# A four-layer transformer block: inputs normalised by GpSimd, weighed heads drained by ScalarE, new orders of the outer stages

### What does this kernel compute?

```python
def layer_norm(x, w, b):
    mu = jnp.mean(x, axis=-1, keepdims=True)
    var = jnp.mean(jnp.square(x - mu), axis=-1, keepdims=True)
    return (x - mu) * jax.lax.rsqrt(var + EPS) * w + b

def attend(q, k, v, mask):                      # 16 heads
    p = jax.nn.softmax(masked(q @ k.T * scale, mask), axis=-1)
    return p @ v

# layer 0: x += attend(ln(x) @ q_w, ctx @ k_w, ctx @ v_w) @ cproj_w;  x += gelu(ln(x) @ fc_w) @ proj_w
# layer 1: queries from x, keys and values from [ctx, x]; x1 = attend(...) @ out_w + x
#          x = x + gelu(rmsnorm(x1) @ mlp_w1) @ mlp_w2
# layer 2, heads of 128, twice: h = ln(x); keys and values from ctx plus one key bias_k, value bias_v per head
#          x += softmax([h K, h bias_k] / sqrt(128)) [V, bias_v] @ wo;   then an MLP (M2)
# layer 3: self attention (L3s, causal mask), cross attention to ctx (L3c), MLP; masks are soft:
#          scores = scores * mask - 10000.0 * (1.0 - mask)
```

### What does the change do?

- The normalised inputs (`xn`) of the outer stages move from VectorE to GpSimd (`XN_ON`); those of layer 1's output (`L1 out`), which open stage B, and those between the two attentions of stage B (`next_xn`) move to ScalarE, as x * rstd + nb, where GpSimd makes nb = -mean * rstd.
- The weighed heads of 16 (`heads`) are drained by ScalarE in both outer stages (`HEADS_ON`), where VectorE did it.
- ScalarE runs a small exponential first (`warm`), and waits for the turned columns and for the parity-masked key biases only where it first uses them; VectorE makes the latter behind the first statistics.
- In stage B the clamp of the maximum at zero and the subtraction become one VectorE operation on the scores' negative (`bshifted`), with scale -1 in the exponential; the own term is clamped at 1 in the sum.
- Both outer stages share one set of small tiles, and `value_weights` waits for the last weighing of stage A.
- Both orders are new lists; the PSUM bank that ends each projection's step is chosen anew with them.

```diff
@@ -51,6 +51,14 @@
 PIECE = WEIGHT_COLS // (NP_ - 2)
 
 
+def xn_on(name, of):
+    return "ACT" if of == "out" else XN_ON[name]
+
+
+def xn_signal(name, of):
+    return "xn_act" if xn_on(name, of) == "ACT" else "xn_pool"
+
+
 def earlier(of, things, n=1):
 
     at = things.index(of) - n
@@ -63,6 +71,9 @@
 BANKS = {("q", 0): (0, 1), ("k", 0): (2, 3), ("q", 1): (6, 7), ("k", 1): (4, 5)}
 
 AHEAD = (2, 3, 4)
+
+XN_ON = {"L0": "POOL", "L1": "POOL", "M2": "POOL", "L3s": "POOL", "L3c": "POOL"}
+HEADS_ON = {"A": "ACT", "C": "ACT"}
 
 LO_ON_POOL = {(2, 0), (2, 1), (2, 2)}
 KEY_BIASES = {"L0": ("L0_k_b", 0), "L1": ("L1_k_b", 0), "L3s": ("L3_b_qkv", 2), "L3c": ("L3_b_kv", 0)}
...
@@ -335,79 +348,79 @@
-    stats L0 in 0 0, ctx 0 1, stats L0 in 0 1, xn L0 in 0 0, xn L0 in 0 1, stats L0 in 1 0, stats L0 in 1 1, turn_in L0 in 0 0, xn L0 in 1 0, k L0 0 0 2,
-    stats L0 in 2 0, q L0 0 1, xn L0 in 1 1, ctx 2 7, xn L0 in 2 0, stats L0 in 3 0, scores 0, minima 0, turn_in L0 in 1 5, ctx 1 7, exp 0 0, exp 0 1,
...
+    stats L0 in 0 0, ctx 0 7, xn L0 in 0 0, k L0 0 0 3, stats L0 in 0 1, ctx 1 4, xn L0 in 0 1, turn_in L0 in 0 2, stats L0 in 1 0, ctx 2 3,
+    stats L0 in 2 0, stats L0 in 1 1, xn L0 in 1 0, stats L0 in 2 1, xn L0 in 1 1, xn L0 in 2 0, q L0 0 5, stats L0 in 3 0, xn L0 in 2 1,
+    residual L0 attn 0, ctx 3 4, stats L0 in 3 1, scores 0, xn L0 in 3 0, minima 0, turn_in L0 in 1 5, k L0 1 0 4, scores 1, exp 0 0, even 0 0,
...
@@ -483,7 +496,8 @@
                 pe.wait_ge(s["down_added"].sem, s["down_added"].at(("L0", k, SB - 1)))
                 features(event, m.x(k), z, "ACT")
             else:
-                pe.wait_ge(s["xn_made"].sem, s["xn_made"].at((name, of, k, SB - 1)))
+                on = xn_signal(name, of)
+                pe.wait_ge(s[on].sem, s[on].at((name, of, k, SB - 1)))
                 features(event, part.xn[k], z, "ACT")
 
         def queries(name, k, z):
@@ -816,16 +830,6 @@
                 i = dve.tensor_scalar(ve, var, 1e-5, None, ALU.add)
             i.then_inc(s["ve_made"].sem, s["ve_made"].mark(event))
 
-        def normalise(name, of, k, b):
-            event = (name, of, k, b)
-            rstd = part.rstd[k][:, b:b + 1]
-            dve.wait_ge(s["rstd_made"].sem, s["rstd_made"].at(event))
-            if (name, of) == ("L1", "mlp"):
-                i = dve.tensor_scalar(part.xn[k][:, b, :], part.xb[k][:, b, :], rstd, None, ALU.mult)
-            else:
-                i = dve.tensor_scalar(part.xn[k][:, b, :], m.x(k)[:, b, :], part.mv[k][:, b, 0:1], rstd, ALU.subtract, ALU.mult)
-            i.then_inc(s["xn_made"].sem, s["xn_made"].mark(event))
-
         def queries(name, k):
             event, ly = (name, "q", k), layers[name]
             z = d.bank[event]
@@ -894,8 +898,8 @@
                 (context_mask if a[0] else key_mask)()
             if what == "stats":
                 stats(*a)
-            elif what == "xn":
-                normalise(*a)
+                if a == ("L0", "in", 0, SB - 1):
+                    parities()
             elif what == "q":
                 queries(*a[:2])
             elif what == "down":
@@ -908,7 +912,7 @@
                 minimum(*a, 1)
             elif what == "even":
                 reciprocal(*a)
-            elif what == "weigh" and units[a[0]][2:] in ENDS:
+            elif what == "weigh" and units[a[0]][2:] in ENDS and HEADS_ON[st] == "DVE":
                 heads(*a)
             elif what == "project":
                 project(*a)
@@ -943,13 +947,6 @@
         dve.wait_ge(s["stats_made"].sem, s["stats_made"].at(("N", k, SB - 1, "mv")))
         dve.tensor_scalar(m.nve[k][:, :], m.nmv[k][:, :, 1], 1e-5, None, ALU.add).then_inc(s["ve_made"].sem, s["ve_made"].mark(("N", k)))
 
-    def next_xn(k):
-        x = m.x(k)
-        dve.wait_ge(s["rstd_made"].sem, s["rstd_made"].at(("N", k)))
-        for b in range(SB):
-            dve.tensor_scalar(m.nxn[k][:, b, :], x[:, b, :], m.nmv[k][:, b, 0:1], m.nrstd[k][:, b:b + 1], ALU.subtract, ALU.mult).then_inc(
-                s["nxn_made"].sem, s["nxn_made"].mark((k, b)))
-
     def queries_of(j, head):
         z = BANKS["q", head % 2][0]
         dve.wait_ge(s["q_projected"].sem, s["q_projected"].at((j, "q", head)))
@@ -965,13 +962,13 @@
         dve.wait_ge(s["scored"].sem, s["scored"].at(event))
         if last:
             dve.wait_ge(s["own_made"].sem, s["own_made"].at((*last, h)))
-        dve.tensor_reduce(mx, sc, AX.X, ALU.max).then_inc(s["max_made"].sem, s["max_made"].mark((event, "keys")))
-        dve.wait_ge(s["max_made"].sem, s["max_made"].at((event, "keys")))
-        dve.tensor_scalar(mx, mx, 0.0, None, ALU.max).then_inc(s["max_made"].sem, s["max_made"].mark(event))
+        dve.tensor_reduce(mx, sc, AX.X, ALU.max).then_inc(s["max_made"].sem, s["max_made"].mark(event))
         dve.wait_ge(s["max_made"].sem, s["max_made"].at(event))
         if last:
             dve.wait_ge(s["weights_turned"].sem, s["weights_turned"].at((*last, h, 1)))
-        dve.tensor_tensor(tv, sc, mx.unsqueeze(2).to_broadcast([P, B, S]), ALU.subtract).then_inc(s["bshifted"].sem, s["bshifted"].mark(event))
+
+        dve.scalar_tensor_tensor(out=tv, in0=mx.unsqueeze(2).to_broadcast([P, B, S]), scalar=0.0, in1=sc, op0=ALU.max, op1=ALU.subtract).then_inc(
+            s["bshifted"].sem, s["bshifted"].mark(event))
 
     def divide_by_sum(j, turn, h):
         event, total, last = (j, turn, h), m.sum[:, h, :], earlier((j, turn), TURNS)
@@ -979,7 +976,7 @@
         dve.wait_ge(s["exp_made"].sem, s["exp_made"].at(event))
         dve.tensor_reduce(total, tv, AX.X, ALU.add).then_inc(s["summed"].sem, s["summed"].mark(event))
         dve.wait_ge(s["summed"].sem, s["summed"].at(event))
-        dve.tensor_tensor(total, total, m.own[:, h, :], ALU.add).then_inc(s["total_made"].sem, s["total_made"].mark(event))
+        dve.scalar_tensor_tensor(out=total, in0=m.own[:, h, :], scalar=1.0, in1=total, op0=ALU.min, op1=ALU.add).then_inc(s["total_made"].sem, s["total_made"].mark(event))
         dve.wait_ge(s["total_made"].sem, s["total_made"].at(event))
         if last:
             dve.wait_ge(s["normalised"].sem, s["normalised"].at((*last, h)))
@@ -1026,14 +1023,16 @@
         dve.tensor_tensor(col["L2_bk" + j], col["L2_bk" + j], col["L2_bias_k" + j], ALU.subtract).then_inc(
             s["cols_made"].sem, s["cols_made"].mark("cols"))
     dve.wait_ge(s["cols_made"].sem, s["cols_made"].at("cols"))
-    dve.wait_ge(s["ident_made"].sem, s["ident_made"].at("of_head"))
-    dve.tensor_reduce(m.parity[:, :], m.of_head[:, :].rearrange("p (j n) -> p n j", n=2), AX.X, ALU.add).then_inc(
-        s["parity_made"].sem, s["parity_made"].mark("parity"))
-    dve.wait_ge(s["parity_made"].sem, s["parity_made"].at("parity"))
-    for n, (name, first) in enumerate(KEY_BIASES.values()):
-        for z in range(2):
-            i = dve.tensor_scalar(m.bk_parity[:, n, :, z], m.col[name][:, first:first + C], m.parity[:, z:z + 1], None, ALU.mult)
-    i.then_inc(s["parity_made"].sem, s["parity_made"].mark("biases"))
+    def parities():
+        dve.wait_ge(s["ident_made"].sem, s["ident_made"].at("of_head"))
+        dve.tensor_reduce(m.parity[:, :], m.of_head[:, :].rearrange("p (j n) -> p n j", n=2), AX.X, ALU.add).then_inc(
+            s["parity_made"].sem, s["parity_made"].mark("parity"))
+        dve.wait_ge(s["parity_made"].sem, s["parity_made"].at("parity"))
+        for n, (name, first) in enumerate(KEY_BIASES.values()):
+            for z in range(2):
+                i = dve.tensor_scalar(m.bk_parity[:, n, :, z], m.col[name][:, first:first + C], m.parity[:, z:z + 1], None, ALU.mult)
+        i.then_inc(s["parity_made"].sem, s["parity_made"].mark("biases"))
+
     def key_mask():
         dve.wait_ge(s["mask0_loaded"].sem, 16)
         dve.tensor_scalar(m.m0[:, :, :].rearrange("p b s -> p (b s)"), m.m0_raw, 0.0, BIG, ALU.is_equal, ALU.mult).then_inc(
@@ -1092,9 +1091,7 @@
             next_stats(0)
             for k in range(1, NS):
                 output(1, turn, k)
-                next_xn(k - 1)
                 next_stats(k)
-            next_xn(NS - 1)
             lower_part(2, NS - 1, m.nh[NS - 1])
             queries_of(2, 0)
             for n in range(3):
@@ -1105,7 +1102,12 @@
 
 def scalar_program(nc, m, s, d):
     act, bank = nc.scalar, m.bank
-    zeroed = set()
+    known = set()
+
+    def once(signal, event):
+        if (signal, event) not in known:
+            known.add((signal, event))
+            act.wait_ge(s[signal].sem, s[signal].at(event))
 
     def affine(dst, src, scale, bias):
         return act.activation(dst, src, ACT.Identity, bias=0.0 if bias is None else bias, scale=1.0 if scale is None else scale)
@@ -1116,6 +1118,8 @@
             return
         scale, bias = (None if n is None else m.col[n] for n in ln)
         k = d.bank[event]
+        if ln != (None, None):
+            once("cols_made", "cols")
         act.wait_ge(s["turned"].sem, s["turned"].at(event))
```

(101 more changed lines are left out.)

118 lines of the change are left out of this document (50 added, 68 removed).

### What does the profiler show before the change?

The page is one execution under the profiler, slowest core; times in us unless marked ns, Lnnn a source line. Parts: engine busy times, 40 slices in busy tenths (PEclk is TensorE's granted clock), DMA queues, the critical chain, the costliest instruction groups (busy, mean ns, idle before and its releaser), DMA issues.

```text
span 1096.9 us, 20208 instructions
## 1 busy us (share of the span) xinstructions
PE 1051.5 (96%) x7794; PEld 921.7 (84%) x7794; DVE 780.4 (71%) x1217; ACT 576.7 (53%) x1250; POOL 537.0 (49%) x547
## 2 busy tenths in 40 slices
PE   6999999999999999999998999999999999987898
PEld 4778887888888999999986999999998878766787
DVE  6988788889545766766567666765665588999871
ACT  4988787778433223222242323333233678878682
POOL 2644344444643443443375433443523388887860
PEclk9999999999999999999999999999999999999999
DMA  8200000000112222212130011110000000000000
GB/s 337 104 1 21 1 1 2 1 1 2 48 59 77 78 68 68 72 35 68 39 100 14 27 39 40 39 39 22 28 1 1 1 1 1 1 1 1 11 10 20
DMA packets 33782, 40.65 MB, mean 37 GB/s; under 512 B 2111, under 2 KB 31257, under 8 KB 32025
## 3 DMA queue, kind: packets, MB, share of 16 engines
q1 hardware_dynamic: 33689, 39.38, 10.9%
HBM read 38.32 MB, written 1.05 MB: 36 GB/s over the span
## 4 chain that ended last, share of the span: by engine, by line
PE 71%; DVE 13%; issue 5%; POOL 5%; ACT 5%; DMA 0%; SPq 0%; POOLq 0%; DVEq 0%; ACTq 0%
PE psum L640 14%; PE psum L467 12%; PE psum L534 8%; PE psum L699 7%; PE psum L654 7%; PE psum L687 4%; PE psum L668 4%; PE psum L560 4%; PE psum L550 2%; ACT C tile L1165 2%; PE psum L575 2%; PE psum L677 2%; PE psum L518 2%; DVE C xn L826 2%; DVE C sum L873 1%
## 5 line engine op out<-in xcount | busy, mean ns | idle before, releaser
L1382 POOL TENSOR_TENSOR B tile<-B tile,B rec 128x1024 f32<-128x1024 f32 x32 | 60.7, 1897 | 212.3 <-DVE B rec L986 212.3
L1307 POOL TENSOR_TENSOR A tile<-A tile,A rec 128x1024 f32<-128x1024 f32 x48 | 90.8, 1903 | 123.3 <-DVE A rec L875 123.3
L1209 ACT ACTIVATE B own<-B max 128x8 f32<-128x8 f32 x32 | 6.7, 210 | 194.3 <-DVE B tile L974 194.3
L1165 ACT ACTIVATE A tile<-A tile,A min 128x128 f32<-128x128 f32 (+1 forms) x256 | 91.4, 449 | 6.1 <-DVE A min L868 5.9
L1165 ACT ACTIVATE C tile<-C tile,C min 128x128 f32<-128x128 f32 x256 | 77.6, 392 | 11.8 <-DVE C min L868 11.8
L1111 ACT ACTIVATE B kT<-psum,B bcol 128x1024 f32<-128x1024 f32 x32 | 35.7, 1116 | 88.9 <-PE psum L640 88.9
L1014 DVE TENSOR_TENSOR x_all<-x_all,psum 128x512 f32<-128x512 f32 x64 | 42.5, 684 | 55.2 <-PE psum L699 55.2
L467 PE MATMUL psum<-C hT,weights 128*128 128x256 f32 x352 | 81.6, 385 | 0.2 <-ACT C hT L1111 0.2
L467 PE MATMUL psum<-A hT,weights 128*128 128x256 f32 x352 | 81.4, 384 | 0.1
L467 PEld LDWEIGHTS psum<-C hT,weights 128*128 128x128 f32 x352 | 66.4, 192 | 11.0 <-ACT C hT L1111 1.0
L654 PE MATMUL psum<-B v hi,B cT hi 128*128 128x256 f32 x256 | 74.6, 291 | 1.0 <-DVE x_all L1014 1.0
(11 more groups left out here) (198 smaller groups left out, 3139.7 us busy)
## 6 DMA issues: line engine op xcount, KB each, us to landing
weights<-in_weights_c SPq DMA_DIRECT2D x6, 1024.0 KB, 6.2
raw<-in_wq SPq DMA_DIRECT2D x32, 128.0 KB, 2.5
raw<-in_wk SPq DMA_DIRECT2D x32, 128.0 KB, 2.9
raw<-in_wv SPq DMA_DIRECT2D x16, 256.0 KB, 2.5
raw<-in_wo SPq DMA_DIRECT2D x16, 256.0 KB, 2.8
weights<-in_weights_a SPq DMA_DIRECT2D x1, 3072.0 KB, 21.2
weights<-in_weights_a SPq DMA_DIRECT2D x1, 2048.0 KB, 11.5
wide<-in_bias_v SPq DMA_DIRECT2D x2, 1024.0 KB, 4.5
```

What stands on the lines that cost most here:

```text
L1165: i = act.activation(of_head, of_head, ACT.Exp, bias=part.min[:, u % 4, h:h + 1], scale=-1.0)
L1307: pool.tensor_tensor(tile(u, ly.nk), tile(u, ly.nk), part.rec[:, u % 4, 0:ly.per].unsqueeze(2).to_broadcast([P, ly.per, ly.nk]), ALU.mult) ...
L1382: pool.tensor_tensor(tv, tv, m.brec[:, h, :].unsqueeze(2).to_broadcast([P, B, S]), ALU.mult).then_inc(s["normalised"].sem, s["normalised"] ...
```

### How fast was the old version?

| what | value |
|---|---|
| time, median of 3 (lowest to highest) | 1100.99 us (1098.34 to 1101.16) |
| the profiled execution's own time | 1098.16 us |
| its span | 1096.9 us |
| mean granted clock of TensorE | 0.994 |
| TensorE busy | 1051.5 us, 96% of the span |
| VectorE (DVE) busy | 780.4 us, 71% |
| ScalarE (ACT) busy | 576.7 us, 53% |
| GpSimd (POOL) busy | 537.0 us, 49% |
| DMA | 40.65 MB, 37 GB/s in the mean |

### What did the forecast say?

The prediction took TensorE to bound the kernel nearly everywhere, so only its idle time could be won. Gains of 6 (last stage), 3 (start) and 1 us (middle) made 10 us from 1101, so 1091 us, between 1080 and 1102.

### Did it help?

Run time stayed within half a per cent, down by 0.33%.

The changed kernel takes 1095.91 us, the median of 20 runs (1094.8 to 1098.34), and the kernel before, run beside it, 1100.15 us (1095.94 to 1104.46). The ratio is 0.9967, with a 95% interval of [0.9955, 0.9979]: 4.2 us faster, 10 us forecast. The two lowest times lie only 1.1 us apart. The kernel before scatters much more: its median lies 4.2 us above its lowest time, that of the changed kernel 1.1 us. A second comparison, with ten executions of the changed kernel later on, gave 2.2 us (0.9977 [0.996, 0.9995], experiment 9).

What follows compares the result with a forecast made beforehand.

Steps and rivals of the forecast that it cites:

- TensorE bounds, and only its idle time can be won: Nearly everywhere in the kernel TensorE is the limit; only its idle time, 34.7 us in four stretches, can be won.
- A normalisation on GpSimd takes 0.64 us: Last stage: 256 elements cost half of GpSimd's 1274 ns for 512, so 26 normalised inputs add 16.6 us.
- VectorE's 1152 ns were its price: Last stage: normalised inputs taken from VectorE free 29.5 us there, at 1152 ns each.
- Freed VectorE time turns into 6 us of TensorE's in stage C: Last stage: work moved from full VectorE to GpSimd, with a little more room, wins about 6 of 15.6 idle us.
- The start wins 3 us: First 27.0 us: parities behind the first statistics and the exponentials' table loaded ahead win about 3 of 10.1 idle us.
- the rest of the stage gave nothing: Stage one after its start: it is full there and gives nothing.
- The middle wins 1 us by fewer VectorE steps: Middle stage: only 9.0 of 500 us are idle for TensorE; fewer VectorE steps win about 1 us.
- The rival: Last stage: normalisations at 1.27 us, 33 us against 28.0 free, make GpSimd the limit: 1106 us; chance of slower 0.13.
- The range: Whole kernel: predicted time between 1080 and 1102 us, around 1091 us.
- the sum of 6 + 3 + 1: Whole kernel: last stage 6, start 3 and middle stage 1 us make 10 us from 1101, so 1091 us.

Runs made afterwards that it cites:

- experiment 9: The changed kernel run once more, with nothing altered, against the kernel before: 1096.64 us (1094.67 to 1098.52), ratio 0.9977 [0.996, 0.9995].

### Why the forecast gain was more than twice the measured one

**What happened, outright.** The forecast gain was 10 us. The change is 4.2 us faster (0.9967 [0.9955, 0.9979]), and 2.2 us in a second comparison (0.9977 [0.996, 0.9995]), because stage C, forecast to win 6 us, lost 2 to 4. From stage B's last projection of an odd head's keys to the end, the two traces of the changed kernel show 306.6 and 306.1 us, the kernel before 302.7, and the kernel before with only stage B's softmax changed 304.0. With stage C alone put back (old list, normalised inputs and heads' drains on VectorE) it is 302.7 us again, and the whole kernel takes 1093.2 us beside 1098.6 for the kernel before (0.9945 [0.9928, 0.9962]). The intervals of the two ratios overlap; the traces do not, and neither do the times of these two kernels once they are sorted by clock, on which they depend: the lower the mean granted clock of an execution, the longer it takes.

| mean granted clock of the execution | before, us (executions) | changed | changed, with stage C put back |
|---|---|---|---|
| 0.997 | 1096.1 (11) | 1095.1 (7) | 1092.4 (2) |
| 0.995 | 1097.9 (7) | 1096.4 (19) | 1093.0 (6) |
| 0.994 | 1099.6 (26) | 1097.8 (4) | 1094.8 (2) |
| 0.992 and lower | 1102.7 (25) | none | none |

At the same clock the change is 1.0 to 1.8 us faster, and stage C's part of it costs 2.7 to 3.4 us. The rest of the 4.2 us goes with the clock: none of its 30 executions had one of 0.992 or lower, and 25 of 69 of the kernel before did (those that ran beside the later runs, as their clocks are known). The table does not account for all scatter: at 0.994 the kernel before ranges from 1098.2 to 1101.7 us.

**TensorE bounds, and only its idle time can be won: right.** It is busy 96% of the span before and after. That transposes wait for normalised inputs, and that the move, with its new list, takes these waits away, was right too: 8.5 us became 1.2 in stage C and 3.5 became 0.3 in stage A.

**A normalisation on GpSimd takes 0.64 us: wrong, it takes 1.22.** I halved the time of a two-input addition of 512 columns (1274 ns). With half of the columns the operation takes 0.80 us, so by these two points 0.37 us are fixed and 3.3 ns go to a column. The 32 of stage C took 39.1 us where I had added 16.6 for 26. The operation takes two steps in one, subtract and multiply; the one with a multiplication alone took 0.93 us at the same width. VectorE's own median for it was 415 ns. The Trainium skill, page "GPSIMD Engine Reference", section 4.1, has GpSimd about half as fast as VectorE for two-input operations and roughly at line rate for one-input ones; here a one-input operation with two scalars for each partition was 2.9 times slower, so the measurement decides.

**VectorE's 1152 ns were its price: a misreading.** 1152 ns is the mean of the 26 operations behind 845 us, 1013 that of all 32 of the stage, whose first is at 831 us. Their minimum, median and maximum stand in the view of their line in the kernel before:

```profile
L826 DVE TENSOR_SCALAR C xn<-x_all,C mv,C rstd x32: 362/415/2541, 831.3 to 1070.8; 128x256 f32<-128x256 f32 x32
```

The long ones ended with an operation of GpSimd, as these two timeline lines of the kernel before show (start, length, engine):

```profile
972.91 2.54 DVE L826 TENSOR_SCALAR C xn<-x_all,C mv,C rstd 128x256 f32<-128x256 f32 x1
```
```profile
970.58 4.72 POOL L1301 TENSOR_TENSOR C tile<-ms,C tile 128x1024 f32<-128x1024 f32 x2 [0.21 <-DVE C tile L858]
```

GpSimd ends its pair at 975.30, VectorE its operation at 975.45, 2.54 us after it began, of which 0.4 is its own work. Three more long ones (2.10, 2.05 and 1.91 us) ended at 895.24, 941.84 and 960.00 us, each 0.14 to 0.16 us behind the end of an operation of GpSimd. The Trainium skill, page "GPSIMD Engine Reference", section "Specifications", says that the two engines share interfaces to SBUF and that VectorE instructions in a two-port mode or with two SBUF inputs contend for them; the stalls agree, though the trace doesn't show the mode. So moving 32 operations of 0.4 us to an engine that needs 1.22 us removed a real stall, but it cost more work in all than it saved: 31.8 us on VectorE became 39.1 on GpSimd.

**Freed VectorE time turns into 6 us of TensorE's in stage C: wrong, this is the step that fails most.** Between 890 and 1060 us, the dense part, TensorE was busy 152.50 us before and 152.10 after, VectorE 155.50 and 127.01, ScalarE 137.07 and 144.22, GpSimd 140.47 and 161.30. The rows, before and after, have from:to, length, the busy us of TensorE, its weight loads, VectorE, ScalarE and GpSimd, then the granted clock and DMA:

```profile
890.00:1060.00 170.00, 152.50 (x1308) 124.16 (x1312) 155.50 (x243) 137.07 (x361) 140.47 (x83) 0.99 0.01 3
```
```profile
890.00:1060.00 170.00, 152.10 (x1391) 122.72 (x1390) 127.01 (x198) 144.22 (x392) 161.30 (x103) 0.99 0.01 3
```

Freeing 28 us of VectorE bought nothing there, because the waits only changed their name: 8.5 us for normalised inputs became 1.2, and 0.9 us for ScalarE's drain of transposed inputs and GpSimd's division became 11.2. All of TensorE's waits that the profile lists from 845 us to the end add up to 17.4 us before and 17.6 after. The longest of these waits, 2.88 us at 1017, stands behind this row of ScalarE's work:

```profile
1007.88 4.79 ACT L1185 ACTIVATE C tile<-C tile,outer min 128x128 f32<-128x128 f32 x16 [0.99 <-DVE outer min L872]
1012.58 0.60 ACT L1113 ACTIVATE C OT<-psum,cols 128x128 f32<-128x128 f32 x2
1013.19 1.28 ACT L1152 ACT_TABLE_LOAD   x1
1014.49 1.57 ACT L1152 ACTIVATE C aT<-psum,cols 128x256 f32<-128x256 f32 x4
1015.93 1.04 ACT L1113 ACTIVATE C hT<-psum,cols 128x256 f32<-128x256 f32 x2
```

The drain that TensorE wants comes last, behind sixteen exponentials, two drains of heads, a table load of 1.28 us and four activations. (The Trainium skill, page "ScalarE: Activation LUTs", section "What ACT_TABLE_LOAD costs", has about 1283 ns for the load; the trace agrees.) No single engine's load explains it: with GpSimd's operation at half the width (the other half of the columns left as they lay), the waits for drain and division stayed at 6.0 and 5.0 us and the stretch to the end went only to 305.0; with the heads' drains back on VectorE the kernel took 1101.8 us; with the normalised inputs back on VectorE 1104.4; with them on ScalarE 1160.6. In all of these the list of steps was kept, and the list decides what stands in front of what. Stage C's old list with the new engines took 1122.2 us, with 28.4 us of waits for GpSimd's inputs, beside 1093.2 with the old list and the old engines. So under the old list the move of inputs and drains costs 29 us, the new list gives nearly all of it back, and the two together end 2 to 4 us behind the old pair. I had priced the move and taken the list for neutral. The new list with both kinds of work on VectorE was not run, so what the list is worth on the old engines stays open.

**A good part of what stage C loses** sits at its entry. There nothing else is ready, and the chain runs from the last addition over statistics, GpSimd's power and two normalisations to the transposes. On GpSimd it is longer: the wait in front of the first transposes grew from 0.73 to 1.18 us. The new list adds one of 1.11 us for the drain behind them, and right behind both the changed kernel's clock fell to its lower level, 1.2 GHz (columns as above):

```profile
828.00:831.00 3.00, 1.35 (x7) 1.06 (x8) 2.76 (x11) 1.75 (x3) 2.90 (x5) 0.98 0.00 0
831.00:834.00 3.00, 3.00 (x9) 2.34 (x8) 0.18 (x2) 0.95 (x3) 3.00 (x4) 0.50 0.00 0
834.00:837.00 3.00, 3.00 (x14) 2.60 (x14) 0.00 (x0) 1.28 (x4) 3.00 (x4) 0.95 0.00 0
```

TensorE was idle for 1.65 of the 3 us before, and the fall cost 1.65 us of full clock (half of 3.0 and 5% of 3.0). With the eight inputs of the entry back on VectorE the first wait is 0.25 us, the second still 1.11, this fall is gone (another, as large, is at 1017 us), the stretch takes 304.6 us, and the kernel 1094.4 us beside 1096.6 for the changed one on the same chip; at a mean granted clock of 0.995 it is 1094.6 beside 1096.4. The kernel with GpSimd's operation at half the width has the same relief at the entry (its first wait is 0.32 us, and the fall there is absent), a stretch shorter by 1.1 to 1.6 us, and at 0.995 takes 1095.8 us; so its gain is no sign of an easier dense part. By these two the entry carries 0.6 to 1.8 of the 2.7 to 3.4 us. What is left for the dense part, 1 to 3 us, no run isolates.

**The start wins 3 us: right in direction, sized about twice too high.** Parities moved back and a table loaded ahead were to win 3 of the 10.1 us that TensorE idles in the first 27. The kernel before itself has a fall of the clock at 21 us, so the comparison has to be with the kernel before whose stage B softmax alone was changed, which starts with the old stage A and has no fall in it. In its first 60 us TensorE is busy 46.02 us; in the six traces with the new stage A and no fall there it is busy 46.99 to 48.23. All of stage A, up to the first output of stage B, takes 342.9 us with the old start and 341.4 to 341.7 with the new one: the 1.2 to 1.5 us won are won at the start, and the rest of the stage gave nothing, as forecast. (The first weighing of values starts at 36.5 us before and 37.1 after, but the new list puts other projections in front of it.) The waits of TensorE for normalised inputs (3.5 us) shrank to 0.3, and new ones came, for the context (0.8 us), the weights (1.3 us) and the drains of keys and inputs (0.8 and 0.7 us). Whether the table, the parities or the list did it, no run separates. The rest of the 4.4 us between the first two traces were two falls, at 21 and 333 us, that are in the kernel before alone.

**The middle wins 1 us by fewer VectorE steps: the size is about right, the reason is not shown.** Stage B's stretch took 448.4 and 449.0 us in the two traces with the old stage A and C, and 446.8 to 448.4, 447.7 in the mean, in the nine of the changed kernel and its variants. But the shorter softmax alone is the one with 449.0, so the 1 us came with something else, perhaps the normalised inputs on ScalarE; a term of 1 us is no larger than the 1.6 us by which traces of the same stage B differ. In the times that kernel measured 0.9971 [0.995, 0.9992], 3 us, with the same lowest time. What it changed is how far executions scatter upwards: their median lies 1.4 us above the lowest, where that of the kernel before lies 5.5 us above it in the same comparison. With the whole change it was 1.1 us beside 4.2, and in the second comparison 2.0 beside 2.8. The lowest times of before and after differ by 1.1 us in the first and 1.3 in the second, so most of the measured gain lies in the scatter. One observation fits the softmax as its cause: the fall of the clock at 333 us, beside the first softmax of stage B, is in the one trace without the shorter softmax and in none of the ten with it. Another speaks against it: with the shorter softmax alone 4 of 12 executions still have a mean granted clock of 0.992 or lower, much like the 25 of 69 before, and with the whole change none of 30. The cause of the narrower scatter stays open.

**The rival (GpSimd becomes the limit, 1106 us): half true.** Its price, 1.27 us, was nearly right and GpSimd did fill up (118.6 of the 120 us from 903 to 1023). Its mechanism came out with stage C's old list, as a loss of 26 us beside the change and 28.4 us of waits for GpSimd's inputs; with the new list it did not, as TensorE works on while GpSimd is full.

**The range held the time, the size did not.** 1095.9 lies within 1080 to 1102 and the direction was right, but for the sum of 6 + 3 + 1 the traces show about -3 (stage C), 1.3 (stage A at equal clock) and 1 (stage B). These terms, known to a microsecond or so each, come to -0.7 us, and the times at equal clock to 1.0 to 1.8 us. What lifts that to the 4.2 and 2.2 us measured goes with the rarer low clock, which no term of the sum had; that the direction came out clearly owes something to luck.

### What carries over to other kernels?

Price an operation on its new engine from its own kind, and look at minimum and median before the mean: a mean of 1013 over a median of 415 ns says that the operation stalls, and who ends with it tells on whom. Where engines walk a common list in order, an engine's load says little: the list that took a loss of 26 us out of one placement made three others 5 to 65 us slower, so a move and its order have to be judged together. Keep the entry of a stage, where nothing else is ready, on the fastest engine even if the rest moves, and compare times at equal granted clock, and scatter, as well as medians.
